# Routing of the second and last token ranges split into parts and placed later, in a graph layer with routed experts

**Trace summary.** One profiled execution on the slowest core, in us unless ns is written; L12 is line 12 of the kernel. 1 busy time (PEld: TensorE's weight loads), 2 busy tenths in 40 slices (PEclk: granted clock), 3 DMA queues, 4 the chain that ended last, 5 costly groups with the idle time before them and its releaser, 6 DMA issues.

```text
span 1118.6 us, 25022 instructions
## 1 busy us (share of the span) xinstructions
PE 1052.3 (94%) x6224; PEld 914.5 (82%) x6225; DVE 380.3 (34%) x1148; ACT 486.7 (44%) x1416; POOL 577.9 (52%) x582
## 2 busy tenths in 40 slices
PE   7999979997792999999999999999999999999996
PEld 5667858554451989999999999999999999999995
DVE  4562686678862432111111111111111111111111
ACT  2656631343443544444444444444444444444441
POOL 2555777683564665777675433433334333343332
PEclk9999989997886999999999999999999999999998
DMA  9323122363357667778777877777777777777772
GB/s 283 109 85 104 50 56 59 134 219 133 123 189 251 213 177 233 198 237 244 220 228 222 251 224 224 224 223 224 224 224 223 225 223 224 223 223 223 223 211 37
DMA packets 150629, 213.14 MB, mean 191 GB/s; under 512 B 77120, under 2 KB 130368, under 8 KB 136000
## 3 DMA queue, kind: packets, MB, share of 16 engines
q1 hardware_dynamic: 121888, 176.26, 49.7%
q0 software_dynamic: 27456, 36.39, 14.8%
q10 hardware_dynamic: 1248, 0.08, 0.1%
HBM read 164.01 MB, written 48.66 MB: 190 GB/s over the span
## 4 chain that ended last, share of the span: by engine, by line
PE 77%; DVE 7%; DMA 6%; issue 4%; POOL 4%; ACT 2%; POOLq 0%; DVEq 0%; SPq 0%; ACTq 0%
PE bank L1421 31%; PE bank L1432 30%; PE bank L1212 9%; PE bank L1333 4%; POOL slots L484 1%; DMA rows_out<-RING,GM 1%; POOL RING L469 1%; POOL RING L466 1%; PE bank L1207 1%; DMA regroup<-RING 1%; ACT KX L687 1%; DMA RING<-x4p,GM 1%; PE bank L1344 1%; DVE X L914 1%; DMA GM<-w_in 1%
## 5 line engine op out<-in xcount | busy, mean ns | idle before, releaser
L735 ACT ACTIVATE HGT<-bank,GM 128x128 f32<-128x128 f32 x840 | 228.6, 383 | 374.3 <-PE bank L1421 371.6
L1432 PE MATMUL bank<-KX,HGT 128*128 x1680 | 379.9, 379 | 0.2 <-ACT HGT L735 0.2
L1432 PEld LDWEIGHTS bank<-KX,HGT 128*128 128x128 f32 x1680 | 311.3, 190 | 38.4 <-issue 0.4
L526 POOL DMA_INDIRECT rows_out<-RING,GM x105 | 168.1, 1601 | 276.6 <-DMA rows_out<-RING,GM 116.7
L1421 PE MATMUL bank<-RING,GM 128*128 128x128 f32 x1696 | 202.5, 279 | 23.5 <-ACT RING L726 21.5
L1421 PEld LDWEIGHTS bank<-RING,GM 128*128 128x128 f32 x1696 | 201.5, 195 | 27.2 <-issue 24.7
L1421 PEld LDWEIGHTS bank<-RING,X 128*128 128x128 f32 x1664 | 193.8, 192 | 3.7 <-issue 1.1
L1421 PE MATMUL bank<-RING,X 128*128 128x128 f32 x1664 | 194.3, 275 | 0.7 <-issue 0.7
L1149 DVE TENSOR_TENSOR RING<-bank,X 128x256 f32<-128x256 f32 x105 | 44.6, 425 | 350.6 <-issue 221.0
L514 POOL DMA_INDIRECT RING<-x4p,GM x105 | 105.3, 1003 | 87.5 <-POOL GM L511 74.3
L726 ACT ACTIVATE RING<-RING,GM 128x128 f32<-128x128 f32 x210 | 108.2, 637 | 41.6 <-DVE RING L1166 41.5
(11 more groups left out here) (230 smaller groups left out, 895.8 us busy)
## 6 DMA issues: line engine op xcount, KB each, us to landing
GM<-w_in SPq DMA_DIRECT2D x53, 1024.0 KB, 5.2
X<-w_in SPq DMA_DIRECT2D x52, 1024.0 KB
regroup<-RING SPq DMA_DIRECT2D x105, 128.0 KB
RING<-regroup SPq DMA_DIRECT2D x105, 128.0 KB
KX<-w_in SPq DMA_DIRECT2D x8, 1024.0 KB, 5.4
xt_table<-KX SPq DMA_DIRECT2D x7, 1036.0 KB, 4.6
X<-x_in SPq DMA_DIRECT2D x6, 896.0 KB, 10.9
rows_out<-X SPq DMA_DIRECT2D x7, 512.0 KB, 3.7
```

Of the source, the lines that this page charges most:

```text
L526: nc.gpsimd.indirect_dma_start(out=out, out_offset=bass.IndirectOffsetOnAxis(ap=idx[:, 2 + u:3 + u], axis=0), in_=yw[:, u, :], in_offset=N ...
L735: last = nc.scalar.activation(hidT[:, u, c * P:(c + 1) * P], bank[4 + 2 * u + c // HC][:, ds(c % HC * P, P)], ACT.Gelu, bias=b1_sb[:, ds(e ...
L1432: mm = nc.tensor.matmul(bank[1 + u][:, 0:C], hidT[:, u, c * P:(c + 1) * P], w2_all[:, ds(e * (2 * HC * C) + c * C, C)], start=(c == 0), st ...
```

**Old kernel.**

| what | value |
|---|---|
| median of 3 runs (lowest to highest) | 1120.24 us (1118.97 to 1120.28) |
| profiled execution: own time, span | 1120.63 us, 1118.6 us |
| PE busy over the span | 1052.3 us (94%) |
| DVE, ACT, POOL busy | 380.3, 486.7, 577.9 us |
| 250 to 280 us: PE busy, DVE busy, granted clock | 23.64 us, 25.46 us, 0.77 |
| 280 to 310 us | 23.08 us, 26.33 us, 0.85 |
| 310 to 340 us | 27.41 us, 17.00 us, 0.92 |
| 340 to 370 us | 9.59 us, 9.28 us, 0.60 |
| 370 to 400 us | 29.82 us, 13.93 us, 1.00 |
| 430 to 1118 us | 677.17 us of 688, 127.22 us, 0.99 |

**Task.**

```python
xn = layernorm(x)
alpha = softmax(leaky_relu(al[row] + ar[col]), axis=heads)      # 4 heads
gnn = broadcast((alpha[:, :, None] * (xn @ W)[col]).sum(heads))  # sum over 4 heads
k = softmax(xn @ Wk, axis=rows); context = k^T v per head
gate = sigmoid(gelu(ln(xn) @ Wg1 + bg1) @ Wg2 + bg2)
x4 = x + gnn + ((q @ context) * gate) @ Wproj + bproj
logits = layernorm(x4) @ Wr + br; top_p, top_idx = top_k(softmax(logits), 2)
xe = layernorm(layernorm(x4)) * ln_g[e] + ln_b[e]
out = x4 + sum over the 2 experts of weight * (gelu(xe @ W1[e] + b1[e]) @ W2[e] + b2[e])
```

**Change tried.**

`choose` becomes `first` (best expert) and `second` (second best and counts). For range 1 they stand in steps 11 and 12 of the second pass instead of step 9, the counting in step 13 instead of 10, `place` in step 14, and `tiles(1)` after the transposes of the first four expert tiles. `tiles(0)` moves from step 7 to step 10. Range 2 is chosen, placed and listed beside expert tiles 0, 1, 4 and 5. GpSimd scatters range 0 in larger lots, powers one unit fewer before `load_slots(0)`, and scatters range 1 after expert gathers 1, 3 and 5. The fetch of the first expert weights moves from step 13 to step 11, the regrouping of expert tiles 0 and 1 and their transposes and scalings to the end of the second pass. The head sum, one reduction over a strided view, becomes two additions.

```diff
-        PLACED = {7: 0, 10: 1}
+        FIRST, SECOND, COUNTED, PLACED, LISTED = {6: 0, 11: 1}, {6: 0, 12: 1}, {7: 0, 13: 1}, {7: 0, 14: 1}, {10: 0}
-        A1B_MIX = {30: 0, 44: 1}; A2_MIX = {5: 2, 9: 3}
+        A1B_MIX = {30: 0};        A2_MIX = {1: 1, 5: 2, 9: 3}
 # SyncE, second pass
-                if u == 13:
+                if u == 11:
                     for j in range(2):
-                        sp.wait_ge(b_outd[j], 16 * 5)
-                    sp.wait_ge(b_xf, 35)
+                        sp.wait_ge(b_outd[j], stored(28, j))
+                    sp.wait_ge(b_xf, 28)
                     sp.wait_ge(g_addl, NB)
                     ...
                     fetch_w1(0, 0)
                     fetch_w1(1, 1)
                 if u == NU + 1:
-                    for t in range(2):
-                        store(t, t, 0)
-                        load(t, t, 0)
+                    for t in range(2, 4):
+                        store(t, t - 2, 1)
+                        if t == 2:
+                            load(t, t - 2, 1)
                 for v in range(SCALED[u - 1] if u else 0, SCALED[u]):
                     ...
+                if u == 13:
+                    for t in range(2):
+                        store(t, t, 0)
+                        load(t, t, 0)
 # GpSimd
-            AHEAD = [(7, 0), (8, 4), (9, 9), (10, 14), (11, 20), (11, 22)]
+            AHEAD = [(7, 4), (8, 9), (9, 15), (10, 20), (11, 22)]
             ...
+            load_slots(0)
             inverse_spreads2(12)
-            load_slots(0)
             ...
-            FILL = {0: (13, 0), 1: (14, 4), 3: (14, 6), 5: (14, 4)}
+            FILL = {1: (13, 0), 3: (14, 8), 5: (14, 6)}
 # ScalarE, second pass
+                if u == NU + 1:
+                    act.wait_ge(l_f, 3 * 16)
+                    act.wait_ge(s_list, 1)
+                    rows(0, 0, expert(0))
+                    rows(1, 1, expert(1))
                 for v in range(SCALED[u - 1] if u else 0, SCALED[u]):
                     norms(v)
-                if u in PLACED:
-                    odds(PLACED[u])
+                if u in COUNTED:
+                    odds(COUNTED[u])
 # ScalarE, experts
-            rows(0, 0, expert(0))
-            step_f(0, 0)
-            odds(2)
-            step_f(1, 1)
+            gelu(0, 0, expert(0))
+            step_f(1, 1)
+            step_f(2, 0)
+            step_f(3, 1)
+            odds(2)
 # VectorE, head_mix
-                nc.vector.tensor_reduce(GM[:, a:e, :], ring[:, s:s + n, 0:HG * HW].rearrange("p t (h c) -> p t c h", h=HG), AX.X, ALU.add).then_inc(g_mix, 1)
+                nc.vector.tensor_tensor(rows4[:, :, 0:2, :], rows4[:, :, 0:2, :], rows4[:, :, 2:4, :], ALU.add).then_inc(g_half, 1)
+                dve.wait_ge(g_half, b + 1)
+                nc.vector.tensor_tensor(GM[:, a:e, :], rows4[:, :, 0, :], rows4[:, :, 1, :], ALU.add).then_inc(g_mix, 1)
 # VectorE, second pass
             for u in range(NU + 2):
                 if u < NU:
                     gated(u)
                 ...
+                if u == NU + 1:
+                    turn(0, 0, 0)
+                    turn(1, 1, 0)
                 ...
-                if u in PLACED:
-                    place(PLACED[u])
-                    tiles(PLACED[u])
-                if u + 1 in PLACED:
-                    choose(PLACED[u + 1])
+                if u in FIRST:
+                    first(FIRST[u])
+                if u in SECOND:
+                    second(SECOND[u])
+                if u in PLACED:
+                    place(PLACED[u])
+                if u in LISTED:
+                    tiles(LISTED[u])
 # VectorE, experts
-            turn(0, 0, 0)
-            turn(1, 1, 0)
-            choose(2)
             turn(2, 0, 1)
             turn(3, 1, 1)
+            tiles(1)
+            dve.wait_ge(l_b2, 16)
             dve.wait_ge(l_tab[0], 16)
-            result(0, 0, 0)
-            turn(4, 0, 2)
-            place(2)
-            result(1, 1, 0)
-            turn(5, 1, 2)
-            tiles(2)
+            beside = {0: [first], 1: [second], 4: [place], 5: [tiles]}
+            for t in range(6):
+                result(t, t % 2, 0)
+                turn(t + 4, t % 2, t // 2 + 2)
+                for part in beside.get(t, []):
+                    part(2)
 # TensorE
-                if u - 1 in PLACED:
-                    pe.wait_ge(s_posc, PLACED[u - 1] + 1)
+                if u - 1 in COUNTED:
+                    pe.wait_ge(s_posc, COUNTED[u - 1] + 1)
             ...
-                if u in PLACED:
+                if u in COUNTED:
                     pe.wait_ge(b_og, 2 * u + 1)
-                    counted(PLACED[u])
+                    counted(COUNTED[u])
             ...
             second(0, 0)
-            counted(2)
+            pe.wait_ge(s_posc, 2)
             ...
-            step(2, 0, 1)
-            step(3, 1, 1)
-            pairs(pe, 4, LAT[1] - 2, step)
+            for t in range(2, 6):
+                step(t, t % 2, t // 2)
+            counted(2)
+            pairs(pe, 6, LAT[1] - 2, step)
```

More of the change, by code:

```diff
@@ L185, in gps_layer @@
         g_rows = sems("g", "rows0 rows1")
-        g_al, g_lk, g_mx, g_sub, g_exp, g_sum, g_inv, g_alpha, g_prod, g_mix, g_addx, g_addl = sems(
-            "g", "al lk mx sub exp sum inv alpha prod mix addx addl")
+        g_al, g_lk, g_mx, g_sub, g_exp, g_sum, g_inv, g_alpha, g_prod, g_half, g_mix, g_addx, g_addl = sems(
+            "g", "al lk mx sub exp sum inv alpha prod half mix addx addl")
         c_zi, c_ns, c_c2, c_tr, c_c2T, c_cv, c_bd, c_m1, c_m1c = sems("c", "zi ns c2 tr c2T cv bd m1 m1c")
@@ L227, in gps_layer @@
         rs_ready = {t: batch_of[t] + 1 for t in range(NT)}
-        A1B_LOGITS, A1B_ALPHA, A1B_MIX = {24: 0, 38: 1}, {27: 0, 41: 1}, {30: 0, 44: 1}
-        A2_LOGITS, A2_ALPHA, A2_MIX = {3: 2, 7: 3, 12: 4}, {3: 2, 7: 3, 12: 4}, {5: 2, 9: 3}
+        A1B_LOGITS, A1B_ALPHA, A1B_MIX = {24: 0, 38: 1}, {27: 0, 41: 1}, {30: 0}
+        A2_LOGITS, A2_ALPHA, A2_MIX = {3: 2, 7: 3, 12: 4}, {3: 2, 7: 3, 12: 4}, {1: 1, 5: 2, 9: 3}
         A2_ADD = {11: 1}
@@ L330, in _ @@
                         sp.dma_start(t, a).then_inc(l_f, 16)
-                    sp.dma_start(b2_all, b2).then_inc(l_b2, 16)
                     sp.wait_ge(s_list, 1)
@@ L334, in _ @@
                     fetch_w1(1, 1)
+                if u == 13:
+                    for j in range(2):
+                        sp.wait_ge(b_outd[j], stored(36, j))
+                    sp.wait_ge(b_xf, 36)
+                    sp.dma_start(b2_all, b2).then_inc(l_b2, 16)
                 if u == NU + 1:
-                    for t in range(2):
-                        store(t, t, 0)
-                        load(t, t, 0)
+                    for t in range(2, 4):
+                        store(t, t - 2, 1)
+                        if t == 2:
+                            load(t, t - 2, 1)
                 for v in range(SCALED[u - 1] if u else 0, SCALED[u]):
@@ L346, in step_w @@
                 store(s + 4, u, h + 2)
-            store(2, 0, 1)
-            load(2, 0, 1)
-            store(3, 1, 1)
             step_w(0, 0, 0)
@@ L537, in enter @@
                         pool.wait_ge(b_xfd[j], stored(RANGES[r][1], j))
+            pool.wait_ge(g_addl, NB)
             pool.wait_ge(s_list, 1)
@@ L728, in rows, with expert @@
                 last.then_inc(f_xe, 1)
+            def expert(t):
+                return act.value_load(te[0:1, ds(t, 1)], min_val=0, max_val=NE - 1)
+            for u in range(NU + 2):
+                if u < NU:
+                    gates(u)
+                if u in B_ALPHA:
+                    alphas(B_ALPHA[u])
+                if 1 <= u <= NU:
+                    a, b = UNITS[u - 1]
+                    for t in range(a, b):
+                        spreads(t)
+                if u == NU + 1:
[3 more added lines that the diff above has]
+                    rows(1, 1, expert(1))
+                for v in range(SCALED[u - 1] if u else 0, SCALED[u]):
+                    norms(v)
+                if u in COUNTED:
+                    odds(COUNTED[u])
             def gelu(t, u, e):
@@ L737, in gelu @@
                 last.then_inc(f_ge, 1)
-            def expert(t):
-                return act.value_load(te[0:1, ds(t, 1)], min_val=0, max_val=NE - 1)
             def step_f(t, u, last=False):
@@ L745, in step_f @@
                 gelu(t, u, expert(t))
-            act.wait_ge(l_f, 3 * 16)
-            act.wait_ge(s_list, 1)
-            rows(0, 0, expert(0))
-            step_f(0, 0)
+            gelu(0, 0, expert(0))
+            step_f(1, 1)
+            step_f(2, 0)
+            step_f(3, 1)
             odds(2)
-            step_f(1, 1)
             def step_i(t, u, i):
                 step_f(t, u)
-            pairs(act, 2, LAT[1] - 2, step_i)
+            pairs(act, 4, LAT[1] - 2, step_i)
             act.wait_ge(s_list, 2)
@@ L1013, in scaled2, with routed @@
```

(43 more changed lines are left out.)

**Effect.** New time over old: 0.9895, so faster.

| | before | after |
|---|---|---|
| median (lowest to highest), 4 runs each | 1120.26 us (1118.97 to 1121.5) | 1108.81 us (1108.19 to 1109.39) |
| ratio of after to before | | 0.9895, 95% interval 0.9879 to 0.9912 |
| profiled execution: own time, span | 1120.63, 1118.6 us | 1108.8, 1107.0 us |
| gate of unit 2 (start of its matmuls) | 212.5 us | 219.2 us |
| gate of unit 6 | 244.6 us | 251.3 us |

The kernel is 11.5 us faster, about half of the 22 us forecast, and 0.8 us above the stated range. The lower rows of the table say where. The second pass is under way 6.7 us late. Between the gates of units 6 and 12 it makes up 14.8 us (58.9 us instead of 73.7). From the gate of unit 12 to the first expert tile it takes 37.9 us instead of 42.1. From there to the end both kernels take the same: 758.9 and 758.2 us.

What follows compares the result with a forecast made beforehand. The prediction took the kernel as TensorE-bound from the first expert tile on, so gain comes from starting that tile earlier: 14 (second pass) - 2 (choosing) + 10 (expert start) = 22 us off 1120, predicted 1098 us, range 1089 to 1108.

Steps and rivals of the forecast that it cites:

- the stated range: Whole kernel: 1098 us predicted, range 1089 to 1108 us.
- What bounds the kernel: From the first expert tile on: TensorE-bound, 677 of 688 us PE busy; the gain is an earlier start of that tile.
- Second pass, 14 us from routing and head sums: Second pass, steps 9 and 10: 14 us of routing leave, list 0 returns (about 4), three head sums save 4 us.
- the unit whose scales are powered at 321.9 comes 14 us earlier: Late second pass: this unit, powered at 321.9 us, was to come 14 us earlier; choosing beside later units gives back 2.
- Start of the experts, 10 us less choosing's 2: Before the first expert tile: about 9 of 21.5 us waiting go, 9 to 12 left; 10 summed, choosing costs 2.
- The sum: Whole kernel: 14 - 2 + 10 = 22 us off 1120.
- The strongest way to be slower: Start chains up, first tile stays at 360 us; tiles 4 and 5 behind eight scatters starve PE: about 1124 us, slower 0.03.

**Why the prediction was wrong: a moved head mix that it never priced.**

**Main cause of the outcome.** The kernel is 11.5 us faster (ratio 0.9895) because range 1 is no longer chosen, placed and listed in steps 9 and 10 of the second pass, where VectorE was the pace and TensorE waited 6.9 us and then ran at low clock. With that routing alone put back early, the kernel took 1119.0 us beside 1118.9 for the kernel before: the whole gain went. It is only half of the forecast mostly because another line of the change, the second head mix moved to a later place, cost 7.1 us: with that mix alone put back the kernel took 1099.3 us beside 1118.9 (ratio 0.9832).

**What bounds the kernel: right.** From the first expert tile on, the kernel before took 758.2 us and the changed one 758.9. The gain is what the first tile moved, 12.3 us (360.4 to 348.1).

**Second pass, 14 us from routing and head sums: right in mechanism and size, for the steps it spoke of.** Between the gates of units 6 and 12 the change takes 58.9 us instead of 73.7, a gain of 14.8. With the routing put back early this way took 70.3 us, so the routing gave 11.4 (10 were expected of it); with the head sum as one reduction again it took 61.9, so the two adds gave 3.0 (4 were expected). The reduction also cost 3.0 us before unit 2, which the forecast did not count, and 4.7 us by the whole kernel's time. The head sum was put at 1.3 us for two adds and measured 1.46 (0.92 and 0.54) instead of 2.63; the multiply that the estimate was scaled from takes 1.37 us, not 1.39. The Trainium skill says of a reduction on VectorE, in "VectorE: DVE Perf Modes", section "Rules for kernel authors", that it is the slowest operation there and that on a hot path one should consider restructuring it. The traces agree: for the same 365 sums a partition, 2.63 us against 1.46.

**The failed step: "the unit whose scales are powered at 321.9 comes 14 us earlier".** It came 5.5 us earlier (316.3). Of the missing 8.5 us, 1.8 are GpSimd's: the unit's input was ready at 314.6, but GpSimd was still issuing its larger lot of scatters. The other 6.7 are there before the second pass is well under way: its unit 2 starts at 219.2 us instead of 212.5, where the forecast took it to start as before. The change also moved the second head mix out of the keys' loop. That let the context end 5.9 us earlier, at 188.5 us, which looks like a gain. But its end releases two 1 MB fetches of expert weights, now ahead of the last gather of the neighbour batch that VectorE reads before it takes the context's result. VectorE read the batch 6.3 us after that gather's issue instead of 2.2, at 196.5 us instead of 190.8. TensorE waited 8.0 us and came back at a granted clock of 0.50 (eight matmuls of 128x512 took 5.95 us at 205 us, 3.70 at clock 1.00).

Two runs split this. With only the two fetches held until the batch was read, and the mix left where the change put it, the gather was read 2.3 us after its issue and the kernel took 1103.3 us beside 1120.8 (ratio 0.9856, 4.3 us better than the change). With the mix put back the ratio was 0.9832, another 2.8 us, inside the runs' spread. The traces of the two put that second part down to the clock: TensorE came back at 194.5 us in both, but with the mix left moved it had been idle for 4.1 us, its clock from 195 to 200 us was 0.50 and not 1.00, and unit 2 started 3.8 us later.

That the kernel with the mix put back comes close to the forecast 1098 us is partly luck: its first tile started at 341.5 us, 3 us later than the forecast had it, and its experts took 755.3 us instead of 758.2.

The Trainium skill states in "DMA: Bandwidth & Descriptors", section "Issuing engines are not separate DMA queues", that transfers issued by different engines run on the same 16 DMA engines and interleave. The traces agree: behind SyncE's fetches GpSimd's gather was read 6.3 us after its issue, and 2.3 us after it with these fetches held back.

**Start of the experts, 10 us less choosing's 2: 4.2 us. This is the second step that failed.** The wait ahead of the first tile was forecast at 9 to 12 us and is 11.4, and the placing of range 1 stands ahead of the first transpose as forecast (342.4 to 346.4 us). But the step before it has a new wait of 3.9 us and twelve matmuls at low clock (5.41 us instead of 2.93), and the table load follows the powering of unit 10 by 11.6 us, where the forecast took 9 us off 14.8. The forecast counted GpSimd's instructions (two scatters there instead of eight) and not the landing of its scatters: GpSimd waited 7.3 us for them, with the first weights' fetches, now issued in step 11, on the same DMA engines. With those fetches a step later it waited 2.9 us.

That wait is not worth 7.3 us, as later links of the chain take most of it up. The chain is: table load, two gathers, the powering behind them, new rows, squares, the placing, the first transpose. With the fetches a step later the table load went out 4.2 us earlier but landed after 9.0 us instead of 4.7, and the first gather came at the same time. With the powering put ahead of table load and gathers, the pass ended 6.7 us earlier and the first tile started 2.6 us earlier. With the fetches cut to an eighth the first gather and the first tile came about 2.5 us earlier. From the first gather to the first tile it took 13.3 us with the change, 13.6 and 13.4 with the fetches later and cut, and 9.3 with the powering ahead, where the placing was over before the rows landed. The profiled executions of these three runs were 1.8, 2.8 and 3.8 us shorter than that of the change, each the fastest execution of its kernel, but their ratios (0.9911, 0.9917, 0.9899) have intervals of 1.9, 2.5 and 4.1 us to either side and show no gain. So the traces show the chain; how the missing 3.8 us divide between full DMA engines (share 0.99 to 1.01 from 325 to 335 us with the fetches later or cut) and the order of GpSimd's and VectorE's work stays open.

**The sum.** 22 us were forecast, 14 - 2 + 10. Measured: 14.8 between the gates of units 6 and 12, 4.2 from there to the first tile, less 6.7 before unit 2, less 0.7 after the first tile: 11.6 between the two spans. The first tile's time was missed by 10 us, 6.7 of them the unpriced mix. The strongest way to be slower, eight scatters in a row that starve TensorE at the tiles numbered 4 and 5, did not show: both started without a wait (378.0 and 385.1 us). The nearest wait, 2.04 us at 370.9 us, is at a tile that was gathered before these scatters, and the view names no releaser for it.

**What to carry to other kernels.**

Price every moved line of a diff, also those far from its subject, and for each phase that ends earlier ask which transfers its end releases and who reads from the DMA engines just then. A large weight fetch should wait not only for its space but for the small gathers that an engine in program order is about to read. A phase that ends earlier than the next one can begin leaves TensorE idle, and that can cost time: here it came back at half the clock. A wait that vanishes ahead of a later wait on the same chain is worth little (the second pass ended 6.7 us earlier and the first tile started 2.6 us earlier): see first what ends last.

**What the runs showed of the hardware.**

With two fetches of 1 MB issued 1.6 us ahead of it, a gather of 128 rows was read 6.3 us after its issue, and 2.3 us after it with the fetches held back; by the ratios the whole kernel then took 4.3 us less. After 4.1 us without a matmul TensorE's granted clock was 0.50 from 195 to 200 us, and eight matmuls of 128x512 took 5.29 us; in the run in which it had been busy until the same time it was 1.00, and they took 3.70. A table load of 393 KB landed 4.0 us after its issue before the change and 4.7 with it, and 9.0 us after it in the run in which three 1 MB fetches had been issued in the 2.2 us ahead of it. A sum over four strided parts took 2.63 us as one reduction of 128x1460 to 128x365, and 1.46 us as two adds over the halves.
